# A three-part transformer block: the causal attention stage as one written-out pipeline over four batches

## The chip, the core and the metric

One core of a Trainium2 chip runs the whole program. The metric is device time in microseconds for one execution, from the first to the last instruction of the core and what lies around them. TensorE does the matrix products, VectorE (DVE in the rows) and ScalarE (ACT) read its results out of the PSUM banks, GpSimd (POOL) does row norms, and SyncE (SP) issues DMAs.

## The reference, cut to what matters

```
x = x + 0.5 * local_ffn(layernorm(x))
x = x + causal_attention(layernorm(x))
x = x + 0.5 * local_ffn(layernorm(x))

def causal_attention(r, W_Q, W_K, W_V, W_out, b_out):      # r: 4 x 1024 x 128, 16 heads of 64
    q, k, v = r @ W_Q, r @ W_K, r @ W_V
    s = where(key after query, -1e6, q k^T / 8)
    return (softmax(s) v) W_out summed over heads, + b_out
```

Everything is float32. Products that need full precision but run in the faster rounded form (fp32r) are written as three products of two-part numbers: high x high, high x low, low x high (`PARTS`).

## The kernel before, in words

Stages 1 and 3 (`pe_stack`, `act_stack`, `dve_stack`, `pool_stack`, `sp_stack`) are written out in full, unit after unit; stage 2 is `pe_causal`, `act_causal`, `dve_causal`, `pool_causal` and `sp_causal` (lines 912 to 1465). Each engine has its own program, in an order written out by hand, and semaphores join them.

Stage 2 goes over 4 batches and, in each, over 8 pairs of heads. The function `causal` (line 932) drives every engine: a hardware loop over batches holds `start`, pair 0, a hardware loop over three couples of pairs (1 and 2, 3 and 4, 5 and 6), pair 7, and `flush`. So the pipeline fills and drains once per batch. In the causal part of TensorE's program:

- `start` (L1030) waits until the last exponentials and the last z of the batch before are done, transposes the 8 tiles of the normed x (xn) into ps_qk, waits for its two rounded parts (ScalarE L1162 high, VectorE L1268 low), and makes q, k (`project`, groups 0 to 3) and v (groups 4 and 5) of pair 0.
- `pair_body` (L1050) works through 8 query tiles i. For each: `scores(n, i)` (L962, L969) into ps_qk and ps_s, one bank pair per head; `turn(n, i, h)` (L979) transposes the exponentials of head h into ps_v and ps_t; `values(n, i)` (L995) multiplies with v into ps_z. Tile 7 of a pair is turned and valued inside the next pair (`tail`). `spread_inverses` (L1004) and `project_out` (L1011) finish half a pair, and the q, k (L1020, three rounded matmuls of 512 columns) and v (L1025, four float32 products of 128 columns, each run as two matmuls) of the next pair are made in between (`ahead`), all through the one bank ps_w.
- VectorE takes row maxima (L1278), every other evacuation of the turned exponentials from ps_v (`evacuate`, L1235), the low parts of q and k (`q_rest`, L1225), the copy of v (`v_out`, L1240), 1/sum (L1246, L1249), z (L1256) and the addition to x (`x_add`, L1263). ScalarE takes the exponentials (L1171), the evacuations from ps_t (L1147), the high parts of q and k (`q_out`, L1153) and the spread inverses (`spread_out`, L1158).
- `scores(n, i)` with i from 4 on waits for all exponentials of tile i - 1, since it uses the same banks; for i of 2 and 3 it waits for tile i - 2 and its own bank.
- SP copies the product matrix m of a pair from m_sb to m_cur (L1456, L1463), because an address with the loop's number is not used for weights. GpSimd makes xn of the next batch (L1361) as soon as the turned one is out, and adds the output bias (L1365).

The waits in the loops count with register values, as `1 + UNITS * n`, where n is the number of the pair over all batches.

Of the kernel before, what the change touches and what calls it, by code (L numbers as in the profile page):

```python
# [33 lines left out]
def build_program(nc, x_in, wq_t, wk_t, wv, w_out, b_out, wqkv, qk_scale, wo, ln_g, ln_b,  # L34
# [20 lines left out]
    with ExitStack() as ctx:  # L55
# [77 lines left out]
        xn_t = sb("xn_t", [P, T * P], at=causal)  # L133
        m_sb = sb("m_sb", [P, 2, APAIRS, 2, P], F32R, at=causal)
        wv_sb = sb("wv_sb", [P, AH * ADH], at=causal)
        wout_sb = sb("wout_sb", [P, APAIRS, P], at=causal)

# [4 lines left out]
        m_cur = sb("m_cur", [P, 2, 2, 2, P], F32R, at=causal)  # L142
        va = sb("va", [P, 2, T, P], at=causal)
        ca_p = sb("ca_p", [P, 2, 2, T * P], at=causal)
# [8 lines left out]
        def bank(name, n=1):  # L153
# [13 lines left out]
        wqk_loaded, heads_loaded = sem("wqk_loaded"), sem("heads_loaded")  # L167
# [13 lines left out]
            m_made m_hi m_lo m_copied ca_stats ca_aggr ca_veps ca_rstd ca_xn ca_bias  # L181
            ca_turned ca_xn_hi ca_xn_lo ca_xn_t ca_proj ca_q_hi ca_q_ready ca_v_ready
# [267 lines left out]
        def act_stack(act, p):  # L450
# [28 lines left out]
            for s in range(-1, SLOTS):  # L479
# [94 lines left out]
                if p == 0 and s == NU + 4:  # L574
                    heads_out()

# [78 lines left out]
        def dve_stack(dve, p):  # L655
# [3 lines left out]
            for s in range(-1, SLOTS):  # L659
# [163 lines left out]
                if p == 0 and s == NU + 4:  # L823
                    heads_rest()
                if k == 1 and i + 2 < T:
                    enter_stats(dve, p, i + 2)
# [99 lines left out]
        def start_bank(g):  # L926

            return (ps_s[:, 0:BANK], ps_s[:, BANK:2 * BANK], ps_v, ps_t, ps_w, ps_z)[g]
# [3 lines left out]
        def causal(eng, start, pair_body, flush):  # L932

            with eng.Fori(0, B) as b:
                start(b, APAIRS * b)
                pair_body(b, 0, APAIRS * b, 0, True, False)
                with eng.Fori(0, (APAIRS - 2) // 2) as j:
                    pair_body(b, 2 * j + 1, APAIRS * b + 2 * j + 1, 1, True, True)
                    pair_body(b, 2 * j + 2, APAIRS * b + 2 * j + 2, 0, True, True)
                pair_body(b, APAIRS - 1, APAIRS * b + APAIRS - 1, 1, False, True)  # L940
                flush(b, APAIRS * b + APAIRS)

        def pe_causal(pe):
            pe.wait_ge(S["y2_done"], NT)

            def scores(n, par, i, tail):
                if i == 0:
                    pe.wait_ge(S["ca_q_ready"], 4 * n + 4)
                if i >= HALF:
# [35 lines left out]
            def values(n, par, i):  # L985
# [3 lines left out]
                if i == 0:  # L989
                    pe.wait_ge(S["ca_v_ready"], 2 * n + 2)  # L990
                if i % HALF == 0:
                    pe.wait_ge(S["ca_z_ready"], 1 + 2 * n + i // HALF)
                for kt in range(i + 1):
                    for h in range(2):
                        mm = pe.matmul(ps_z[W * h:W * h + W, P * (i % HALF):P * (i % HALF) + P],  # L995
                                       va[:, par, kt, W * h:W * h + W], ca_pt[:, i % 2, h, kt, :],
# [18 lines left out]
            def project(n, pair, par, g, dst=ps_w):  # L1015
                if g == 0:
                    pe.wait_ge(S["m_copied"], 16 * n + 16)
                if g < 4:
                    for m, (part_m, part_x) in enumerate(PARTS):
                        mm = pe.matmul(dst[:, 0:BANK], m_cur[:, par, g // 2, part_m, :],  # L1020
                                       xn_parts[:, part_x, BANK * (g % 2):BANK * (g % 2) + BANK],
                                       start=(m == 0), stop=(m == len(PARTS) - 1))
                else:
                    for kt in range(GROUP * (g - 4), GROUP * (g - 3)):
                        mm = pe.matmul(dst[:, P * (kt % GROUP):P * (kt % GROUP) + P],  # L1025
                                       xn_t[:, P * kt:P * kt + P],
                                       wv_sb[:, bass.ds(pair * P, P)], start=True, stop=True)
                mm.then_inc(S["ca_proj"], 1)

            def start(b, n):  # L1030

                pe.wait_ge(S["ca_exp"], 1 + UNITS * n)
                pe.wait_ge(S["ca_z_ready"], 1 + 2 * n)
                pe.wait_ge(S["ca_xn"], b + 1)
                for t in range(T):
# [3 lines left out]
                pe.wait_ge(S["ca_xn_lo"], b + 1)  # L1039
                pe.wait_ge(S["ca_pt_dve"], 1 + EV * n)  # L1040
                pe.wait_ge(S["ca_pt_act"], 1 + EV * n)
                for g in range(4):
                    project(n, 0, 0, g, start_bank(g))
                pe.wait_ge(S["ca_xn_t"], b + 1)
                pe.wait_ge(S["ca_x_added"], 1 + 2 * n)
                pe.wait_ge(heads_loaded, 16 * 2)
                for g in (4, 5):
                    project(n, 0, 0, g, start_bank(g))

            def pair_body(b, pair, n, par, ahead, tail):  # L1050
                nxt = (n + 1, pair + 1, 1 - par)
# [11 lines left out]
                if tail:  # L1063
                    values(n - 1, 1 - par, T - 1)
                    pe.wait_ge(S["ca_v_ready"], 2 * n + 2)
# [5 lines left out]
                values(n, par, 0)  # L1071
                if tail:
                    project_out(n - 1, pair - 1, 1)
# [3 lines left out]
                values(n, par, 1)  # L1077
                if ahead:
                    if tail:
                        pe.wait_ge(S["ca_x_added"], 1 + 2 * n)  # L1080
                    else:
                        pe.wait_ge(S["ca_v_ready"], 2 * n + 2)
                    project(*nxt, 0)
# [4 lines left out]
                values(n, par, 2)  # L1088
                if ahead:
                    pe.wait_ge(S["ca_q_ready"], 4 * n + 5)  # L1090
                    project(*nxt, 1)
# [3 lines left out]
                values(n, par, 3)  # L1095
# [6 lines left out]
                if ahead:  # L1102
                    pe.wait_ge(S["ca_rt_ready"], 2 * n + 1)
                    project(*nxt, 2)
# [3 lines left out]
                values(n, par, 4)  # L1108
                if ahead:
                    pe.wait_ge(S["ca_q_ready"], 4 * n + 7)  # L1110
                project_out(n, pair, 0)
                turn(n, 5, 1)
                if ahead:
                    pe.wait_ge(S["ca_x_added"], 1 + 2 * n + 1)
                    project(*nxt, 3)
# [3 lines left out]
                values(n, par, 5)  # L1119
                if ahead:  # L1120
# [3 lines left out]
                if ahead:  # L1124
                    pe.wait_ge(S["ca_v_ready"], 2 * n + 3)
                    project(*nxt, 5)

            def flush(b, n):
                for h in range(2):
                    turn(n - 1, T - 1, h)  # L1130
                values(n - 1, 1, T - 2)
                values(n - 1, 1, T - 1)
                pe.wait_ge(S["ca_x_added"], 1 + 2 * n - 1)
                spread_inverses(n - 1, 1)
                project_out(n - 1, APAIRS - 1, 1)
# [3 lines left out]
        def act_causal(act):  # L1139
# [10 lines left out]
            def q_out(n, par, g, src=ps_w):  # L1150

                act.wait_ge(S["ca_proj"], 1 + 6 * n + g + 1)
# [7 lines left out]
            def start(b, n):  # L1160
                act.wait_ge(S["ca_turned"], 1 + b + 1)
                sc.copy(xn_parts[:, 0, :], ps_qk[:, :]).then_inc(S["ca_xn_hi"], 1)  # L1162
                act.wait_ge(S["ca_xn_lo"], b + 1)
                sc.copy(xn_t[:, :], ps_qk[:, :]).then_inc(S["ca_xn_t"], 1)
                for g in range(4):
                    q_out(n, 0, g, start_bank(g))
# [8 lines left out]
            def pair_body(b, pair, n, par, ahead, tail):  # L1175
# [3 lines left out]
                exponential(n, par, 0, 1)  # L1179
# [440 lines left out]
```

## Time and profile before

| | |
|---|---|
| median of 3 runs | 2759.46 us (2758.84 to 2761.29) |
| the profiled execution | 2753.93 us, span 2750.5 us |
| mean granted TensorE clock | 0.980 of full speed |
| stage 1, by the first transpose of stage 2 | to 746.1 us |
| batches of stage 2, by the cast of x (L1162) | from 748.1, the last from 1707.6 us |
| instructions | 70345 |

The profile of one execution is read by its page (busy shares, the chain that ended last), by windows (busy time of each engine between two times), by waits (who waited for whom, in total), and by a timeline (instructions in order of time, alike ones merged). A timeline row gives the start, the length from the first start to the last end, the engine, the line of the kernel, the operation, output and inputs, shapes, the count, and in brackets the idle time before it and who ended it. Matmuls overlap: the time that a group costs is read from its start to the start of the next, not from its length. PEld is the weight load of a matmul, which runs beside other matmuls.

### The profile page before, as it was taken

Reading aid. Unit: us, or ns where it says so; the run is one execution under the profiler, and the core shown is the slowest. Engines: PE = TensorE matmul, PEld = TensorE weight load, DVE = VectorE, ACT = ScalarE, POOL = GpSimd, SP = SyncE. Lnnn points to the kernel's source line nnn. Section 1 sums busy time; section 2 is a strip of 40 time slices with the busy share of each in tenths; the row PEclk is TensorE's granted clock in tenths of the full one; section 3 lists DMA queues with packets and bytes.
Section 4 is the critical chain, followed back from the end, with each engine's and each line's share of the span. In section 5 each row is a group of like instructions: output and inputs, shape, how many; then the busy total and the mean of one; then the engine's idle time right before and its main releaser. Section 6 shows DMA issues by size and latency. Waiting matters only on the chain.

```text
span 2750.5 us, 70345 instructions
## 1 busy us (share of the span) xinstructions
PE 2518.7 (92%) x27016; PEld 2016.2 (73%) x27016; DVE 1975.0 (72%) x3380; ACT 1715.8 (62%) x4821; POOL 1177.3 (43%) x732
## 2 busy tenths in 40 slices
PE   6899999999699997999989998999968999999997
PEld 5677877777577776777767776777757778778775
DVE  7788878888466665666656665666668888788884
ACT  4677778777555554555545554555536777877875
POOL 7888777888400001000010000000049888778882
PEclk8999999999999999999999999999979999999999
DMA  5111111111100000000000000000001111111111
GB/s 132 31 30 36 29 35 32 32 32 35 46 9 8 8 1 14 9 4 8 1 14 9 8 4 10 9 8 8 1 7 32 32 32 33 34 31 40 40 40 26
DMA packets 82205, 65.29 MB, mean 24 GB/s; under 512 B 39389, under 2 KB 64777, under 8 KB 81929
## 3 DMA queue, kind: packets, MB, share of 16 engines
q1 hardware_dynamic: 81929, 61.57, 9.3%
q8 instruction: 178, 2.92, 0.5%
q14 instruction: 98, 0.80, 0.1%
HBM read 10.17 MB, written 2.10 MB: 4 GB/s over the span
## 4 chain that ended last, share of the span: by engine, by line
PE 67%; DVE 11%; issue 8%; ACT 8%; DMA 3%; POOL 2%; SPq 1%; DVEq 0%; POOLq 0%; ACTq 0%
PE ps_z L995 8%; PE ps_qk L962 7%; PE ps_v L981 5%; PE ps_z L344 4%; PE ps_qk L249 3%; PE ps_s L321 3%; PE ps_z L295 3%; PE ps_w L1020 3%; PE ps_t L361 3%; DMA h<-y 3%; PE ps_w L1011 3%; PE ps_v L249 3%; DVE ca_nmax L1278 2%; PE ps_w L1025 2%; PE ps_t L331 2%
## 5 line engine op out<-in xcount | busy, mean ns | idle before, releaser
L855 POOL TENSOR_TENSOR rn<-ss,minus_half 128x16 f32<-128x16 f32 x128 | 377.9, 2952 | 88.5 <-DVE ss L704 80.4
L505 ACT ACTIVATE probs<-ps_s,nmax 128x128 f32<-128x128 f32 x1024 | 364.1, 381 | 41.4 <-DVE nmax L715 40.7
L1147 ACT COPY ca_pt<-ps_t 128x128 f32<-128x128 f32 (+3 forms) x384 | 163.8, 427 | 330.6 <-PE ps_t L981 330.2
L849 POOL TENSOR_TENSOR t<-t 128x1024 f32<-128x1024 f32 x128 | 303.9, 2374 | 75.6 <-DVE t L692 73.2
L995 PE MATMUL ps_z<-ca_pt,va 128*64 128x128 f32 x4608 | 307.2, 278 | 0.0
L1361 POOL TENSOR_SCALAR xn<-x,ca_mv,ca_rstd 128x128 f32<-128x128 f32 x24 | 18.7, 788 | 621.2 <-PE ps_qk L1036 621.2
L962 PE MATMUL ps_qk<-qm 64*128 64x512 f32 (+2 forms) x1152 | 278.0, 367 | 5.8 <-ACT ca_p L1171 5.8
L962 PE MATMUL ps_s<-qm 64*128 64x512 f32 (+2 forms) x1152 | 277.9, 366 | 0.0
L995 PEld LDWEIGHTS ps_z<-ca_pt,va 128*64 128x64 f32 x4608 | 246.3, 136 | 42.2 <-issue 37.5
L644 POOL TENSOR_TENSOR ln_ve<-ln_mv,eps_t 128x4 f32<-128x4 f32 x16 | 3.3, 204 | 629.4 <-DVE ln_mv L628 629.4
L1171 ACT ACTIVATE ca_p<-ps_qk,ca_nmax 128x128 f32<-128x128 f32 (+7 forms) x256 | 190.5, 744 | 114.9 <-DVE ca_nmax L1278 111.8
L1235 DVE COPY ca_pt<-ps_v 128x512 f32<-128x512 f32 (+3 forms) x384 | 236.9, 617 | 31.8 <-PE ps_v L981 29.3
L1278 DVE TENSOR_REDUCE ca_nmax<-ps_qk 128x1 f32<-128x128 f32 (+7 forms) x256 | 193.2, 755 | 86.4 <-PE ps_s L969 73.4
L981 PE MATMUL ps_v<-ident,ca_p 128*128 128x128 f32 x1344 | 227.6, 286 | 26.0 <-DVE ca_pt L1235 25.9
L859 POOL TENSOR_TENSOR t<-t,rn 128x1024 f32<-128x1024 f32 x128 | 244.0, 1906 | 10.0
L962 PEld LDWEIGHTS ps_qk<-qm 64*128 64x128 f32 x1152 | 184.5, 185 | 82.4 <-issue 38.2
L505 ACT ACTIVATION_READ_ACCUMULATOR probs<-ps_s,nmax 128x1 f32 x1024 | 224.2, 219 | 0.0
L981 PEld LDWEIGHTS ps_v<-ident,ca_p 128*128 128x128 f32 x1344 | 144.6, 141 | 70.9 <-DVE ca_pt L1235 45.8
L1278 DVE TENSOR_REDUCE ca_nmax<-ps_s 128x1 f32<-128x128 f32 (+7 forms) x256 | 191.5, 748 | 0.0
L496 ACT COPY probs_t<-ps_t 128x512 f32<-128x512 f32 x128 | 75.2, 588 | 183.2 <-PE ps_t L331 183.2
L1171 ACT ACTIVATE ca_p<-ps_s,ca_nmax 128x128 f32<-128x128 f32 (+7 forms) x256 | 189.2, 739 | 0.0
L962 PEld LDWEIGHTS ps_s<-qm 64*128 64x128 f32 x1152 | 184.4, 185 | 1.8
(196 smaller groups left out, 6803.3 us busy)
## 6 DMA issues: line engine op xcount, KB each, us to landing
v_mix<-v_cur SPq DMA_DIRECT2D x248, 128.0 KB, 2.4
m_cur<-m_sb SPq DMA_DIRECT2D x32, 256.0 KB, 2.5
h<-y SPq DMA_DIRECT2D x30, 128.0 KB
h<-y SPq DMA_DIRECT2D x30, 127.0 KB
result<-x SPq DMA_DIRECT2D x8, 256.0 KB, 2.6
x<-in_x_in SPq DMA_DIRECT2D x4, 448.0 KB, 7.6
cos_t<-in_rot_cos SPq DMA_DIRECT2D x2, 512.0 KB, 6.4
sin_t<-in_rot_sin SPq DMA_DIRECT2D x2, 512.0 KB, 7.8
```

What stands on the lines that cost most here:

```text
L249: mm = pe.matmul(dst, (h_hi, h_lo)[part_h][:, i % 2, b, 0:P], (wqkv_hi, wqkv_lo)[part_w][:, lay, cols], start=(n == 0), stop=(n == len(PAR ...
L505: e = sc.activation(probs[:, h, :], ps_s[:, P * h:P * h + P], ACT.Exp, bias=nmax[:, v % 2, h:h + 1], accum_out=rsum[:, v % 2, h:h + 1])
L849: g.tensor_tensor(t1[:, s % 2, :, :, :], t1[:, s % 2, :, :, :], t2[:, :, :, :], ALU.add)\
L855: g.tensor_tensor(rn[:, :], ss[:, :], minus_half[:, :], ALU.pow).then_inc(S["powered"], 1)
L859: g.tensor_tensor(t1[:, s % 2, :, :, :], t1[:, s % 2, :, :, :], r.broadcast_to([P, 2, HEADS, DH]), ALU.mult).then_inc(S["scaled"], 1)
L962: pe.matmul((ps_qk, ps_s)[h][:, at + c0:at + c1], qm[r, par, 0, part_q, P * i:P * i + P], qm[r, par, 1, part_k, c0:c1], start=(m == 0), st ...
L981: mm = pe.transpose(dst[:, P * (kt % GROUP):P * (kt % GROUP) + P], ca_p[:, i % 2, h, P * kt:P * kt + P], ident[:])
L995: mm = pe.matmul(ps_z[W * h:W * h + W, P * (i % HALF):P * (i % HALF) + P], va[:, par, kt, W * h:W * h + W], ca_pt[:, i % 2, h, kt, :], sta ...
L1147: sc.copy(ca_pt[:, i % 2, h, GROUP * g:k1, :], ps_t[:, 0:P * (k1 - GROUP * g)])\
L1171: sc.activation(ca_p[:, i % 2, h, 0:keys], (ps_qk, ps_s)[h][:, at:at + keys], ACT.Exp, bias=ca_nmax[:, par, i, h:h + 1], accum_out=ca_rsum ...
L1235: v.tensor_copy(ca_pt[:, i % 2, h, GROUP * g:k1, :], ps_v[:, 0:P * (k1 - GROUP * g)])\
L1278: v.tensor_reduce(ca_nmax[:, par, i, h:h + 1], (ps_qk, ps_s)[h][:, at:at + keys], AX.X, ALU.max, negate=True).then_inc(S["ca_max"], 1)
```

## The change

The loops over batches and pairs are gone: 32 pairs are written out in one pipeline, with one `start` at the front and one `flush` at the end, and every wait counts with a constant. The x of the next batch is turned in pair 6 of a batch, in two halves through ps_w, in the places where other pairs make v. v is made for two pairs at once ("couple") in four quarters of six rounded matmuls of 256 columns, two quarters per pair; wv gets two parts (wv_hi, wv_lo) at the end of stage 1. For the couple at the front of a batch, two quarters are made in pair 7 before and two in pair 0. m is read from m_sb without the copies. In a pair, some steps change places on TensorE, ScalarE and VectorE. `v_later(n)` names the couple and the first of the two quarters that pair n makes at its end, `v_finish(n)` the couple whose last two quarters it makes at its front, `enters(n)` the batch whose x it turns; `enter_out` and `enter_rest` take the high part (ScalarE) and the low part (VectorE) of half an x out of ps_w. At the front, quarters 2 and 3 of the first couple go into the banks of ps_qk, and the first scores wait for all four copies. `sp_causal` is gone.

```diff
         def causal(eng, start, pair_body, flush):
-            with eng.Fori(0, B) as b:
-                start(b, APAIRS * b)
...
-                flush(b, APAIRS * b + APAIRS)
+            start()
+            for n in range(LAST + 1):
+                pair_body(n, n % APAIRS, n % 2)
+            flush(LAST)
+        def v_later(n):
+            couple = n // 2 + 1
+            if n % APAIRS < APAIRS - 2:
+                return couple, 2 * (n % 2)
+            return (couple, 0) if n % APAIRS == APAIRS - 1 and n < LAST else None
+        def v_finish(n):
+            return n // 2 if n and n % APAIRS == 0 else None
+        def enters(n):
+            return n // APAIRS + 1 if n % APAIRS == APAIRS - 2 and n < LAST - 1 else None
@@ TensorE @@
+            def project_v(couple, g, dst=ps_w):
+                pairs = couple % (APAIRS // 2)
+                for kt in range(2 * g, 2 * g + 2):
+                    for m, (part_x, part_w) in enumerate(PARTS):
+                        mm = pe.matmul(dst[:, 2 * P * (kt % 2):2 * P * (kt % 2) + 2 * P],
+                                       xn_parts[:, part_x, P * kt:P * kt + P],
+                                       (wv_hi, wv_lo)[part_w][:, 2 * P * pairs:2 * P * pairs + 2 * P],
+                                       start=(m == 0), stop=(m == len(PARTS) - 1))
+                mm.then_inc(S["ca_v_made"], 1)
+            def turn_next(b, c):
+                pe.wait_ge(S["ca_xn"], b + 1)
+                for t in range(GROUP * c, GROUP * c + GROUP):
+                    mm = pe.transpose(ps_w[:, P * (t % GROUP):P * (t % GROUP) + P], xn[:, t, :], ident[:])
+                mm.then_inc(S["ca_turned"], 1)
             def start():
...
+                for g in range(4):
+                    project_v(0, g, start_bank(4 + g))
@@ TensorE, pair_body @@
                 scores(n, par, 0, tail)
                 scores(n, par, 1, tail)
+                if finish is not None:
+                    pe.wait_ge(S["ca_v_ready"], 4 * finish + 2)
+                    project_v(finish, 2)
                 if tail:
                     turn(n - 1, T - 1, 0)
+                    values(n - 1, T - 2)
                     turn(n - 1, T - 1, 1)
-                    values(n - 1, 1 - par, T - 2)
+                if finish is not None:
+                    pe.wait_ge(S["ca_v_ready"], 4 * finish + 3)
+                    project_v(finish, 3)
...
                 turn(n, 5, 0)
-                values(n, par, 4)
                 if ahead:
                     pe.wait_ge(S["ca_q_ready"], 4 * n + 7)
                 project_out(n, pair, 0)
+                values(n, 4)
                 turn(n, 5, 1)
...
                 turn(n, 6, 0)
                 values(n, 5)
-                    project(*nxt, 4)
+                if later:
+                    pe.wait_ge(S["ca_q_ready"], 4 * n + 8)
+                    project_v(later[0], later[1])
+                if enter:
+                    pe.wait_ge(S["ca_q_ready"], 4 * n + 8)
+                    turn_next(enter, 0)
                 turn(n, 6, 1)
-                    project(*nxt, 5)
+                if later:
+                    pe.wait_ge(S["ca_v_ready"], 4 * later[0] + later[1] + 1)
+                    project_v(later[0], later[1] + 1)
+                if enter:
+                    pe.wait_ge(S["ca_xn_lo"], 2 * enter)
+                    turn_next(enter, 1)
@@ ScalarE, pair_body @@
                 exponential(n, par, 0, 1)
+                exponential(n, par, 1, 0)
                 if tail:
                     evacuate(n - 1, T - 1, 1)
-                exponential(n, par, 1, 0)
                 exponential(n, par, 1, 1)
...
                     evacuate(n, i - 1, 0)
                     exponential(n, par, i, 0)
-                    exponential(n, par, i, 1)
                     if i == 5:
                         spread_out(n, 0)
+                    if i == 7 and enter:
+                        enter_out(enter, 0)
+                    exponential(n, par, i, 1)
                     evacuate(n, i - 1, 1)
...
+                if enter:
+                    enter_out(enter, 1)
@@ VectorE, pair_body @@
                 row_max(n, par, 0, 0)
                 row_max(n, par, 0, 1)
+                if finish is not None:
+                    v_out(finish, 2)
...
                 row_max(n, par, 5, 0)
+                evacuate(n, 4, 0)
                 row_max(n, par, 5, 1)
-                evacuate(n, 4, 0)
                 z_out(n, 0)
...
                 evacuate(n, 6, 0)
+                if later:
+                    v_out(later[0], later[1])
+                if enter:
+                    enter_rest(enter, 0)
                 evacuate(n, 6, 1)
...
@@ end of stage 1, slot NU + 5 @@
+                    act.wait_ge(wv_loaded, 16)
+                    sc.copy(wv_hi[:, :], wv_raw).then_inc(S["wv_hi"], 1)
+                    dve.wait_ge(S["wv_hi"], 1)
+                    v.tensor_tensor(wv_lo[:, :], wv_raw, wv_hi[:, :], ALU.subtract).then_inc(S["wv_lo"], 1)
```

## Rows read from the trace of the kernel before

**Rows 1.** The page: busy time by engine; the chain that ended last, by engine.
```profile
PE 2518.7 (92%) x27016; PEld 2016.2 (73%) x27016; DVE 1975.0 (72%) x3380; ACT 1715.8 (62%) x4821; POOL 1177.3 (43%) x732
...
PE 67%; DVE 11%; issue 8%; ACT 8%; DMA 3%; POOL 2%; SPq 1%; DVEq 0%; POOLq 0%; ACTq 0%
```
**Rows 2.** Windows: length, busy us (count) of PE, PEld, DVE, ACT, POOL; granted clock.
```profile
1198.07:1235.98 37.91, 37.03 (x373) 28.66 (x373) 25.62 (x42) 20.50 (x50) 0.00 (x0) 1.00 0.02 7
1062.77:1072.50 9.73, 4.94 (x14) 3.69 (x15) 1.63 (x2) 2.62 (x3) 5.26 (x7) 0.50 0.02 4
0.00:700.00 700.00, 632.78 (x7292) 520.80 (x7293) 564.68 (x1000) 509.74 (x1569) 573.03 (x352) 0.98 0.18 42
```
**Rows 3.** Instructions of tile xn_parts: duration ns min/median/max, first and last start.
```profile
L1162 ACT CAST xn_parts<-ps_qk x4: 1013/1013/1014, 748.1 to 1707.6; 128x1024 fp32r<-128x1024 f32 x4
L1268 DVE TENSOR_TENSOR xn_parts<-ps_qk,xn_parts x4: 1224/1225/1225, 749.2 to 1708.6; 128x1024 fp32r<-128x1024 f32 x4
```
**Rows 4.** Timeline of TensorE at the seam between batches 0 and 1.
```profile
1062.77 0.47 PE L1036 MATMUL ps_qk<-ident,xn 128*128 128x128 f32 x1 [3.39 <-issue]
1065.38 1.76 PE L1036 MATMUL ps_qk<-ident,xn 128*128 128x128 f32 x7 [2.14 <-issue]
1069.78 2.92 PE L1020 MATMUL ps_s<-xn_parts,m_cur 128*128 128x512 f32 x6 [2.64 <-DVE xn_parts L1268]
```
**Rows 5.** Waits of the pair 1198.07 to 1235.98: us in total, times, longest.
```profile
PEld ps_v L981 <- DVE ca_pt L1235: 1.1, 2, 0.6
...
PE ps_v L981 <- DVE ca_pt L1235: 0.6, 2, 0.3
...
PEld ps_w L1020 <- ACT ca_rt L1158: 0.4, 1, 0.4
PEld ps_w L1020 <- DVE x L1263: 0.4, 1, 0.4
```
**Rows 6.** Timeline of TensorE in the same pair.
```profile
1202.11 0.96 PE L1020 MATMUL ps_w<-xn_parts,m_cur 128*128 128x512 f32 x3
1203.00 0.50 PE L962 MATMUL ps_qk<-qm 64*128 64x512 f32 x1
...
1219.33 0.97 PEld L1025 LDWEIGHTS ps_w<-wv_sb,xn_t 128*128 128x128 f32 x8 [0.17 <-issue]
1219.33 1.16 PE L1025 MATMUL ps_w<-wv_sb,xn_t 128*128 x8
...
1220.32 0.60 PE L981 MATMUL ps_v<-ident,ca_p 128*128 128x128 f32 x4
...
1222.58 0.28 PE L962 MATMUL ps_qk<-qm 64*128 64x256 f32 x1
...
1222.70 0.27 PE L962 MATMUL ps_qk<-qm 64*128 64x256 f32 x1
...
1224.07 0.60 PE L981 MATMUL ps_t<-ident,ca_p 128*128 128x128 f32 x4
1225.02 0.66 PE L981 MATMUL ps_v<-ident,ca_p 128*128 128x128 f32 x4 [0.35 <-DVE ca_pt L1235]
1225.51 0.60 PE L981 MATMUL ps_t<-ident,ca_p 128*128 128x128 f32 x4
1226.04 1.75 PE L995 MATMUL ps_z<-ca_pt,va 128*64 128x128 f32 x28
```
**Rows 7.** Timeline of ScalarE and VectorE in the same pair.
```profile
1202.70 0.20 ACT L1171 ACTIVATION_READ_ACCUMULATOR ca_p<-ps_s,ca_nmax 128x1 f32 x1
...
1206.25 0.68 DVE L1235 COPY ca_pt<-ps_v 128x512 f32<-128x512 f32 x1
...
1206.40 0.89 ACT L1171 ACTIVATE ca_p<-ps_s,ca_nmax 128x768 f32<-128x768 f32 x1
...
1207.27 0.58 ACT L1158 COPY ca_rt<-ps_w 128x512 f32<-128x512 f32 x1
```
**Rows 8.** Waits of TensorE from 0 to 745 us: matmuls that waited for issue.
```profile
PE ps_s L313 <- issue: 1.0, 4, 0.5
```

More of the change, by code:

```diff
@@ L140, in build_program @@
         ca_pt = sb("ca_pt", [P, 2, 2, T, P], at=causal)
-        m_cur = sb("m_cur", [P, 2, 2, 2, P], F32R, at=causal)
-        va = sb("va", [P, 2, T, P], at=causal)
-        ca_p = sb("ca_p", [P, 2, 2, T * P], at=causal)
+        va = sb("va", [P, 2, T, 2 * P], at=causal)
         ca_nmax = sb("ca_nmax", [P, 2, T, 2], at=causal)
@@ L926, in start_bank, with v_asked @@
         def start_bank(g):
-            return (ps_s[:, 0:BANK], ps_s[:, BANK:2 * BANK], ps_v, ps_t, ps_w, ps_z)[g]
+            return (ps_s[:, 0:BANK], ps_s[:, BANK:2 * BANK], ps_v, ps_t, ps_w, ps_z,
+                    ps_qk[:, 0:BANK], ps_qk[:, BANK:2 * BANK])[g]
         EV = groups_before(T) // 2
         def causal(eng, start, pair_body, flush):
-            with eng.Fori(0, B) as b:
-                start(b, APAIRS * b)
[L936 to L940, printed above, removed]
-                flush(b, APAIRS * b + APAIRS)
+            start()
+            for n in range(LAST + 1):
+                pair_body(n, n % APAIRS, n % 2)
+            flush(LAST)
+        LAST = APAIRS * B - 1
+        def v_later(n):
[7 more added lines that the diff above has]
+            return n // APAIRS + 1 if n % APAIRS == APAIRS - 2 and n < LAST - 1 else None
+        def v_asked(n):
+            return sum(2 for m in range(n) if v_later(m)) + 4 + sum(2 for m in range(n + 1) if v_finish(m) is not None)
         def pe_causal(pe):
@@ L983, in turn, with values @@
                     mm.then_inc(S["ca_pt"], 1)
-            def values(n, par, i):
+            def values(n, i):
+                pair = n % APAIRS
                 k = groups_before(i + 1)
@@ L1013, in project_out @@
                 mm.then_inc(S["ca_o"], 1)
[L1015 to L1021, printed above, removed]
-                                       start=(m == 0), stop=(m == len(PARTS) - 1))
[L1023 to L1028, printed above, removed]
@@ L1030, in start, with project @@
-            def start(b, n):
-                pe.wait_ge(S["ca_exp"], 1 + UNITS * n)
-                pe.wait_ge(S["ca_z_ready"], 1 + 2 * n)
-                pe.wait_ge(S["ca_xn"], b + 1)
+            def project(pair, g, dst=ps_w):
+                for m, (part_m, part_x) in enumerate(PARTS):
+                    mm = pe.matmul(dst[:, 0:BANK], m_sb[:, g // 2, pair, part_m, :],
+                                   xn_parts[:, part_x, BANK * (g % 2):BANK * (g % 2) + BANK],
+                                   start=(m == 0), stop=(m == len(PARTS) - 1))
+                mm.then_inc(S["ca_proj"], 1)
@@ L1070, in pair_body @@
                 turn(n, 1, 1)
-                values(n, par, 0)
+                values(n, 0)
                 if tail:
-                    project_out(n - 1, pair - 1, 1)
+                    project_out(n - 1, (pair - 1) % APAIRS, 1)
                 turn(n, 2, 0)
                 turn(n, 2, 1)
-                values(n, par, 1)
+                values(n, 1)
                 if ahead:
@@ L1256, in z_out, with x_add @@
                 v.tensor_tensor(ca_z[:, :], ps_z[:, :], ca_rt[:, :], ALU.mult).then_inc(S["ca_z_ready"], 1)
-            def x_add(b, n, half):
+            def x_add(n, half):
+                b = n // APAIRS
                 dve.wait_ge(S["ca_o"], 2 * n + half + 1)
```

183 lines of the change are left out of this document (94 added, 89 removed).

## The prediction

> **What bounds the kernel now.** I read the page's busy shares and its chain of waits first: TensorE is busy for 92% of the span and carries 67% of the chain [rows 1]. The kernel is bound by TensorE unless a stage says otherwise. The change lies in the causal stage, so next I read that stage by windows of one pair. One pair, from the start of one projection to the same of the next, takes 37.91 us, with TensorE busy for 37.03 of them at a granted clock of 1.00 (2.4 GHz), VectorE for 25.62 and ScalarE for 20.50 [rows 2]. So a steady pair is TensorE's own time plus about 0.88 us in which it stands still. Last I read the seam between two batches. The cast of the turned x comes once per batch, at 748.1 us first and 1707.6 us last of four [rows 3]: a batch takes (1707.6 - 748.1)/3 = 319.83 us. Eight steady pairs are 8 x 37.91 = 303.3 us. So 16.5 us of each batch are the seam: the flush, the turning of x, the first projections, and a pair 0 and a pair 7 without neighbours. The timeline there shows TensorE standing for 3.39 and 2.14 us around the first transpose with no releaser, then 2.64 us for VectorE's remainder of x [rows 4]. After so much standing the granted clock is 0.50 (1.2 GHz) for 9.73 us [rows 2], and the first six product matmuls take 2.92 us [rows 4] where three take 0.89 in a steady pair (1202.11 to 1203.00) [rows 6].
>
> **The change, part by part.** The sum is made against the profiled execution, 2753.93 us (span 2750.5); the median of the runs is 2759.46, 5.5 us above it, and I carry the difference over to the median.
>
> 1. *Seams.* Three of the four go: the outer loop ends and restarts three times between batches. Removed: 3 x 16.5 = 49.5 us. Added per seam: eight transposes of xn in pair 6, in two groups; four of them take 0.53 us from start to next start (1225.51 to 1226.04) [rows 6]. They stand where two calls of the v projection would, and those two calls move into pair 0 of the next batch. So a seam adds just 2 x 0.53 = 1.1 us to TensorE. Waits that it adds: ScalarE's copy of the first half goes between exponential (7,0) and (7,1), and exponential (7,1) is what the next pair's first scores wait for. I followed this by start times: the copy follows the transposes, exponential (7,1) ends some 1.2 us later than now, and TensorE, which also waits for VectorE's first remainder before the second four transposes, arrives about then. Taken: nothing; both ends: 0 to 1.2 us, the 1.2 from the wait for one 1.01 to 1.22 us cast or subtraction of that width [rows 3]. VectorE's and ScalarE's second half delays the row maxima of pair 7, whose first user is covered by turn(7) and values(6). Sum: -49.5 + 3.3 = -46.2 us.
>
> 2. *Orders inside a pair.* Four stalls are addressed. The waits of one pair name them: the transposes wait 0.6 us in two places for VectorE's copies of ca_pt, and the weight loads wait 1.1 us there, 0.4 us for ScalarE's ca_rt and 0.4 us for VectorE's addition to x [rows 5]. After the change values(6) stands between the two turns of tile 7, so the copy that releases ps_v is long done. evacuate(4,0) stands before row_max(5,1), so the second turn of tile 4 finds ps_v free. spread_out stands before exponential (5,1), so project 2 finds ca_rt. project_out stands before values(4), so x_add is done when project 3 wants ps_w. What a stall is worth: the two groups of four transposes for tile 7 start 0.95 us apart (1224.07 to 1225.02) where the same work without a wait takes 0.53 (1225.51 to 1226.04) [rows 6]: 0.42 us lost for 0.35 us of idle, 1.2 times. With the same factor the 0.88 us of a pair are 1.06. What is late next: exponential (5,1), now behind spread_out and behind one more copy on VectorE. ScalarE starts spread_out at 1207.27 now, behind exponential (5,1) at 1206.40 and its 0.89 us; the copy that VectorE moves ahead takes 0.68 [rows 7]. In the new order exponential (5,1) ends near 1208.3, and scores(6), which waits for it, would start near 1208.3 by TensorE's own time: a margin of nothing, so I take 0.06 off. Taken: 1.0 us per pair, 31 pairs (the last has no successor): -31 us. Ends: 0 (other waits take their place, first rival) and 31 x 1.2 = 37 us.
>
> 3. *v for two pairs in rounded products.* Before, a call is four float32 products that run as eight matmuls: 0.99 us to the next start (1219.33 to 1220.32). After, a call is six rounded matmuls of 256 columns. The sum of columns is that of a q or k projection (3 x 512), which takes 0.89 us, and 256-column rounded matmuls of the scores start 0.12 us apart (1222.58 to 1222.70), so six take 0.1 + 6 x 0.12 = 0.82 [rows 6]. Taken 0.84, a gain of 0.15 a call, 62 calls outside the start: -9.3 us. Ends: -0.20 x 62 = -12.4, and the second rival. These matmuls load 128 x 128 weights each time; that these hide is seen in the same place: eight weight loads fill 0.97 us beside the eight matmuls of L1025 [rows 6], so they run at one per 0.12 us. The row just named speaks against it.
>
> 4. *Start.* Four v calls instead of two before pair 0, and the first scores wait for the last copy, since two of the calls use the banks of the scores: 2 x 0.84 + 0.68 (one more copy, [rows 7]) = +2.4 us, once. The copy of xn_t goes, but it lay beside TensorE's projections.
>
> 5. *Split of wv.* A cast and a subtraction of 128 x 1024 near the end of the first stage, 1.01 and 1.22 us [rows 3]. They run while TensorE widens the last tile; the gates after them wait for the Gelu that comes later. Taken 0, at most +2.2 where that cover is gone.
>
> 6. *Loops and DMAs.* 32 copies of m into m_cur and their issues leave SP's queue; no row of TensorE's waits names them. Taken 0; ends 0 and -1. Written-out code is at issue in the third rival.
>
> Sum: -46.2 - 31 - 9.3 + 2.4 = -84.1 us. 2753.93 - 84.1 = 2669.8 for the profiled execution, **2675 us** for the median. Its own range: seams -3 (their added transposes hidden too) to +4, orders -6 to +10 (a third of them lost), v -3 to +4, loops -1, split +2: 2675 - 13 to 2675 + 20, 2662 to 2695.
>
> **Rivals.**
>
> *The order edits give nothing.* Exponential (5,1) becomes late by what the other stalls gave, or each stall moves to the next bank. For: the margin at scores(6) is nil, and scores(5), at 1203.00 [rows 6], already starts within 0.1 us of the end of the exponential that it waits for, 1202.70 + 0.20 [rows 7]. Against: VectorE and ScalarE stand for over 12 us of a pair [rows 2], and the four stalls lie at four places, of which only one borders on that exponential. Time: 2675 + 31 = 2706. Chance 0.12.
>
> *Weight loads of the v products are exposed.* Then a matmul costs a load of 0.97/8 = 0.12 us on top of 0.12, a call 0.1 + 6 x 0.24 = 1.54 us, 0.70 more than taken: 62 x 0.70 = 43 us, 2718. Against: the L1025 loads above. Chance 0.05. By the page's rule named above it would be this time.
>
> *Slower: written-out code does not arrive in time.* Place: TensorE's instruction stream, 373 matmuls and as many weight loads per pair [rows 2], each executed once and never again. Price: the only jump that shows is the seam, 3.39 + 2.14 = 5.5 us [rows 4]. One such stall per pair is 32 x 5.5 = 176 us: 2851. It decides from 84/32 = 2.6 us per pair. Against: the first stage is written out already and issues 7292 matmuls in 700 us [rows 2], 10.4 per us, more than the 9.8 of a pair, with 1.0 us of idle on matmuls put down to issue [rows 8]. Chance 0.03.
>
> **How the numbers follow.** Forecast 0.80, rivals 0.12, 0.05 and 0.03. A measurement of this kernel can tell about 0.2%, 5.5 us, from no change. Forecast and the first two rivals are all faster by more; "same" needs the third rival at its threshold, 0.01, and slower is the rest of it, 0.03: faster 0.96. The range runs from 2662 to 2706, the first rival's time, and leaves out the second and third rivals and some of the forecast's tails.
>
> **What would show it.** A pair of 36.6 us (37.91 - 1.0 - 2 x 0.15) between equal places, with no wait of L981 for ca_pt and none of project 2 for ca_rt; batches of eight such pairs plus 1 us, no transposes on ps_qk after the first batch, no issue idle at the seam and the upper clock level all through; v calls of 0.84 us. Wrong, if scores(6) waits for ca_p by more than 0.1 us, if v calls take over 1.0 us, if the first scores of pair 7 wait for ca_p by over 1 us, or if issue idle shows on TensorE every few pairs.

## The result and the profile after

The changed kernel takes 2659.43 us (median of 4 runs, 2657.90 to 2662.28) against 2759.16 us for the kernel before beside it (4 runs): ratio 0.9644, 95% interval 0.963 to 0.9657. The gain is 99.7 us, where 84 was forecast; the time lies under the lower end of the forecast's range, 2662 to 2706 us. Profiled execution against profiled execution it is 2753.93 - 2660.27 = 93.7 us.

The page of the kernel after: span, busy time by engine, and the chain by engine.
```profile
span 2658.3 us, 66734 instructions
...
PE 2483.4 (93%) x26888; PEld 1998.2 (75%) x26888; DVE 1975.8 (74%) x3384; ACT 1712.2 (64%) x4821; POOL 1178.1 (44%) x732
...
PE 77%; DVE 8%; ACT 7%; issue 4%; DMA 3%; POOL 1%; SPq 1%; POOLq 0%; DVEq 0%; ACTq 0%
```
Beside [rows 1], TensorE's share of the chain rose from 67 to 77% and "issue" fell from 8 to 4%.

Windows of the kernel after, columns as in [rows 2]: one steady pair, then a stretch of the start.
```profile
1180.32:1216.49 36.17, 36.04 (x370) 28.28 (x369) 25.62 (x43) 20.50 (x51) 0.00 (x0) 1.00 0.01 2
...
763.67:767.39 3.72, 3.72 (x22) 2.17 (x22) 1.33 (x4) 2.26 (x9) 0.00 (x0) 0.54 0.01 2
```
A steady pair takes 36.17 us instead of 37.91, and TensorE stands still for 0.13 of them instead of 0.88. Its busy time fell as well, from 37.03 to 36.04. The second window is taken up again with the control run.

The clearest ruler is the first inverse spread of each pair (L1004 before, L1031 after). From this to the next pair's is one interval. Timeline of TensorE in the kernel after, three of them around a change of batch:
```profile
1031.92 0.66 PE L1031 MATMUL ps_w<-ident,ca_rinv 128*128 128x128 f32 x4
...
1069.59 0.66 PE L1031 MATMUL ps_w<-ident,ca_rinv 128*128 128x128 f32 x4
...
1178.09 0.66 PE L1031 MATMUL ps_w<-ident,ca_rinv 128*128 128x128 f32 x4
```
1031.92 to 1069.59 is the interval with the change of batch, 37.67 us; from 1069.59 to 1178.09 there are three steady ones, 36.17 each. So a seam now costs 1.50 us, where 16.5 stood before. From pair 0 to pair 31 the 31 intervals took 1223.79 us before and take 1123.82 now: 99.97 less, where the forecast's first three terms have 86.5. That is the larger part of what it missed.

Timeline of TensorE in one pair of the kernel after, the places that the edits touch:
```profile
1190.41 0.38 PE L1053 MATMUL ps_w<-wv_hi,xn_parts 128*128 128x256 f32 x1
...
1191.24 0.63 PE L1007 MATMUL ps_v<-ident,ca_p 128*128 128x128 f32 x4
...
1194.29 0.66 PE L1007 MATMUL ps_v<-ident,ca_p 128*128 128x128 f32 x4
1194.79 0.60 PE L1007 MATMUL ps_t<-ident,ca_p 128*128 128x128 f32 x4
1195.32 1.75 PE L1022 MATMUL ps_z<-ca_pt,va 128*64 128x128 f32 x28
1197.00 0.66 PE L1007 MATMUL ps_v<-ident,ca_p 128*128 128x128 f32 x4
...
1214.26 0.66 PE L1031 MATMUL ps_w<-ident,ca_rinv 128*128 128x128 f32 x4
1214.76 0.60 PE L1007 MATMUL ps_v<-ident,ca_p 128*128 128x128 f32 x4
1215.19 0.27 PE L1007 MATMUL ps_t<-ident,ca_p 128*128 128x128 f32 x1
1215.59 0.96 PE L1044 MATMUL ps_w<-xn_parts,m_sb 128*128 128x512 f32 x3
1216.49 0.49 PE L988 MATMUL ps_qk<-qm 64*128 64x512 f32 x1
...
1218.04 0.66 PE L1007 MATMUL ps_v<-ident,ca_p 128*128 128x128 f32 x4
...
1218.75 1.06 PE L1038 MATMUL ps_w<-wout_sb,ca_z 128*128 128x128 f32 x8
1219.73 1.31 PE L1022 MATMUL ps_z<-ca_pt,va 128*64 128x128 f32 x20
1220.98 0.66 PE L1007 MATMUL ps_v<-ident,ca_p 128*128 128x128 f32 x4
1221.47 0.38 PE L1007 MATMUL ps_t<-ident,ca_p 128*128 128x128 f32 x2
1221.61 0.96 PE L1044 MATMUL ps_w<-xn_parts,m_sb 128*128 128x512 f32 x3
```
A call of v takes 0.83 us (1190.41 to 1191.24). The two turns of tile 7 now stand on either side of values(6), and neither waits; the first takes 1.03 us (1194.29 to 1195.32). Project 3 starts 0.63 us after the second turn of tile 5 (1220.98 to 1221.61). One stall is left that no row marks as a wait of TensorE: project 2 starts 0.83 us after its turn (1214.76 to 1215.59), with 0.13 us of idle before it (1215.19 + 0.27 = 1215.46, to 1215.59). That is all the idle time of the pair.

The same places in the kernel before, from its timeline:
```profile
1206.10 0.66 PE L1004 MATMUL ps_w<-ident,ca_rinv 128*128 128x128 f32 x4
1206.99 0.66 PE L981 MATMUL ps_v<-ident,ca_p 128*128 128x128 f32 x4 [0.23 <-DVE ca_pt L1235]
...
1207.91 0.96 PE L1020 MATMUL ps_w<-xn_parts,m_cur 128*128 128x512 f32 x3 [0.16 <-ACT ca_rt L1158]
...
1210.35 0.66 PE L981 MATMUL ps_v<-ident,ca_p 128*128 128x128 f32 x4
...
1213.39 0.60 PE L981 MATMUL ps_v<-ident,ca_p 128*128 128x128 f32 x4
1213.83 0.38 PE L981 MATMUL ps_t<-ident,ca_p 128*128 128x128 f32 x2
1214.33 0.96 PE L1020 MATMUL ps_w<-xn_parts,m_cur 128*128 128x512 f32 x3
```
There the second turn of tile 4 came 0.89 us after the spread (1206.10 to 1206.99) where it now comes after 0.50, and project 2 0.92 us after that turn where it now comes after 0.83. Project 3 came 0.94 us after the second turn of tile 5 (1213.39 to 1214.33): 0.31 us are lost. Yet the visible idle is just 0.12 (1213.83 + 0.38 = 1214.21, to 1214.33). In a run without a wait a row overlaps the next one (after: 1221.47 + 0.38 = 1221.85, and project 3 begins at 1221.61, 0.24 earlier). A wait eats that overlap before any idle shows, so the loss is idle plus overlap: 0.12 + 0.24 = 0.36 against 0.31 by starts. Another 0.10 us are lost just ahead of it: from the first turn of tile 5 to project 3 it took 3.98 us before (1210.35 to 1214.33) and takes 3.57 now (1218.04 to 1221.61), 0.41 less.

Waits of the kernel after in the same pair: weight loads and ScalarE.
```profile
PEld ps_qk L988 <- ACT ca_p L1225: 1.1, 3, 0.4
...
PEld ps_w L1044 <- ACT ca_rt L1210: 0.4, 1, 0.4
```
```profile
ACT ca_rt L1210 <- PE ps_w L1031: 0.3, 1, 0.3
```
The waits for ca_pt and for x in [rows 5] are gone; the one for ca_rt is not. ScalarE now stands ready 0.3 us before the spread arrives, so what keeps project 2 is that the spread itself comes late. The weight loads of scores(6) are among those that wait for ca_p, but it costs nothing: scores(6) starts 0.90 us after project 2 (1215.59 to 1216.49), and [rows 6] has 0.89 for such a step (1202.11 to 1203.00).

### The profile page after: what moved, and what is told of

Its sections match the earlier page's. It is cut to its first block, busy times and chain, and to the rows that moved or that the text cites. A ratio compares the mean times of both kernels' runs of the same rounds, so it can differ in the third digit from the quotient of the medians.

```text
span 2658.3 us, 66734 instructions
## 1 busy us (share of the span) xinstructions
PE 2483.4 (93%) x26888; PEld 1998.2 (75%) x26888; DVE 1975.8 (74%) x3384; ACT 1712.2 (64%) x4821; POOL 1178.1 (44%) x732
## 4 chain that ended last, share of the span: by engine, by line
PE 77%; DVE 8%; ACT 7%; issue 4%; DMA 3%; POOL 1%; SPq 1%; POOLq 0%; DVEq 0%; ACTq 0%
PE ps_z L1022 11%; PE ps_qk L988 9%; PE ps_v L1007 7%; PE ps_z L344 5%; PE ps_w L1044 4%; PE ps_t L1007 4%; PE ps_s L321 4%; PE ps_qk L249 3%; DMA h<-y 3%; PE ps_z L295 3%; PE ps_v L249 3%; PE ps_t L361 3%; PE ps_w L1038 2%; PE ps_t L331 2%; PE ps_w L1053 2%
## 5 line engine op out<-in xcount | busy, mean ns | idle before, releaser
L1344 DVE TENSOR_REDUCE ca_nmax<-ps_qk 128x1 f32<-128x128 f32 (+7 forms) x256 | 193.1, 754 | 30.1 <-PE ps_s L995 22.4
L344 PEld LDWEIGHTS ps_z<-v_mix,probs_t 128*64 128x64 f32 x2048 | 128.9, 138 | 77.1 <-issue 61.8
```

Source lines behind the costliest of these rows:

```text
L344: mm = pe.matmul(ps_z[W * w:W * w + W, DH * h:DH * h + DH], probs_t[:, slot(h), W * w:W * w + W], (v_mix, v_cur)[w][:, b, DH * h:DH * h + DH],
L1344: v.tensor_reduce(ca_nmax[:, par, i, h:h + 1], (ps_qk, ps_s)[h][:, at:at + keys], AX.X, ALU.max, negate=True).then_inc(S["ca_max"], 1)
```

## The experiments

Two theories of the missed 13.5 us (99.97 - 86.5) stood in the first four runs: **L**, the loss at each stall by the distance between starts, 0.41 (tile 7) + 0.48 (tile 4 and project 2) + 0.41 (project 3 and the turn ahead of it) = 1.30 us a pair, and **I**, the forecast's rule, idle x 1.2. "Pair" below is the steady interval between first spreads, "change" that with a change of batch. Times of a single run are named so. The expectations put L down to weight loads that cannot run ahead of a stall; what the runs test is the size of the loss, not that cause.

**All order edits undone** (x1).
```diff
-                    values(n - 1, T - 2)
                     turn(n - 1, T - 1, 1)
+                    values(n - 1, T - 2)
...
+                values(n, 4)
                 if ahead:
                     pe.wait_ge(S["ca_q_ready"], 4 * n + 7)
                 project_out(n, pair, 0)
-                values(n, 4)
...
-                exponential(n, par, 1, 0)
                 if tail:
                     evacuate(n - 1, T - 1, 1)
+                exponential(n, par, 1, 0)
...
-                    if i == 5:
-                        spread_out(n, 0)
...
                     exponential(n, par, i, 1)
+                    if i == 5:
+                        spread_out(n, 0)
...
-                evacuate(n, 4, 0)
                 row_max(n, par, 5, 1)
+                evacuate(n, 4, 0)
```

> The changed kernel with all three order edits taken back (values(6) behind both turns of tile 7, spread_out and evacuate(4,0) behind exponential (5,1) and row_max(5,1), project_out behind values(4)), the pipeline and the rounded v kept. Theory L, a stall costs its idle time and the weight loads that cannot run ahead of it: the pair goes from 36.17 to 36.17 + 0.41 + 0.48 + 0.41 = 37.47 us, 31 pairs +40 us, about 2700 us. Theory I, the prediction's own sizing, idle time times 1.2: 36.17 + 1.06 = 37.23 us, +33 us, about 2692. If the orders did nothing and the gain per pair came from written-out code: 36.2 us.

Two spreads in the timeline of that kernel:
```profile
1151.95 0.66 PE L1031 MATMUL ps_w<-ident,ca_rinv 128*128 128x128 f32 x4
...
1189.51 0.66 PE L1031 MATMUL ps_w<-ident,ca_rinv 128*128 128x128 f32 x4
...
1190.49 0.63 PE L1007 MATMUL ps_v<-ident,ca_p 128*128 128x128 f32 x4 [0.32 <-DVE ca_pt L1294]
```
Pair 37.56 us (1189.51 - 1151.95), 1.39 more than after; change 39.37. Time 2700.56 us (2 runs), ratio to before 0.9793 (0.9761 to 0.9825). The orders are worth 1.39 us a pair, and 44.0 us over the 31 intervals: they take 1167.86 us (774.56 to 1942.42) against 1123.82, as a change loses 1.70. L is right to 0.09 us, I (37.23) falls. The last row shows the stall back at the second turn of tile 4: 0.98 us from spread to turn instead of 0.50, with 0.32 of idle marked.

A window of that pair, columns as in [rows 2]:
```profile
1151.95:1189.51 37.56, 36.58 (x370) 28.30 (x369) 25.63 (x43) 20.45 (x51) 0.00 (x0) 1.00 0.01 1
```
TensorE stands still for 0.98 us of it, against 0.13 in the kernel after, and is busy for 36.58 against 36.04. So of the 1.39 us the idle time shows just 0.85; the other 0.54 is overlap of rows that the waits ate, and a busy time counts it as work.

**One order edit undone at a time** (x2: values(6) between the turns of tile 7; x3: spread_out and evacuate(4,0) early; x4: project_out ahead of values(4)); each diff is its part of the one above.

> The changed kernel with values(6) again behind both turns of tile 7 (and ScalarE's second copy of tile 7 again ahead of exponential (1,0)). Both theories: the second turn waits for VectorE's copy again, 0.41 us a pair (L) or 0.42 (I), pair 36.58 us, +13 us. If the stall just moves to another place: under 36.3.

> The changed kernel with spread_out again behind exponential (5,1) and evacuate(4,0) again behind row_max(5,1). L: 0.39 us at the second turn of tile 4 and 0.09 at project 2 come back, pair 36.65 us. I: 0.28 + 0.19 = 0.47, the same within what can be told in sum, but with the larger part at the turn under L (0.39 against 0.28). If exponential (5,1) took back the gain in the changed kernel: no more than 36.3.

> The changed kernel with project_out again behind values(4). This tells L from I: I gives what is left of the idle time, 0.14 x 1.2 = 0.17 us, pair 36.34 us (+5 us in all). L gives 0.41 us, pair 36.58 us (+13 us), because project 3 and the turn ahead of it start without their weights.

Successive spreads of x2, x3 and x4, from their timelines:
```profile
1169.43 0.66 PE L1031 MATMUL ps_w<-ident,ca_rinv 128*128 128x128 f32 x4
...
1206.12 0.66 PE L1031 MATMUL ps_w<-ident,ca_rinv 128*128 128x128 f32 x4
```
```profile
1166.77 0.66 PE L1031 MATMUL ps_w<-ident,ca_rinv 128*128 128x128 f32 x4
...
1203.43 0.66 PE L1031 MATMUL ps_w<-ident,ca_rinv 128*128 128x128 f32 x4
```
```profile
1167.44 0.66 PE L1031 MATMUL ps_w<-ident,ca_rinv 128*128 128x128 f32 x4
...
1204.01 0.66 PE L1031 MATMUL ps_w<-ident,ca_rinv 128*128 128x128 f32 x4
```
Pairs (typical over the run) 36.67, 36.65 and 36.59: +0.50, +0.48, +0.42, in sum 1.40 against the 1.39 of all together. So they add and don't interact. For x2 and x3 the theories lay too close to be told apart; x4 decides, with 0.42 where L has 0.41 and I 0.17. x2 came out 0.08 above both. Its row at the second turn of tile 7 shows why:
```profile
1163.64 0.63 PE L1007 MATMUL ps_v<-ident,ca_p 128*128 128x128 f32 x4 [0.44 <-DVE ca_pt L1294]
```
In this run the wait is 0.44 us instead of the 0.35 of the kernel before, and 0.44 + 0.07 of overlap make the 0.5. Times (one run each): 2677.04, 2673.01, 2675.80 us.

**v in one float32 product** (x5), everything else as after; it leaves the low parts of x and of wv out of v, whose products are taken from the high parts alone.
```diff
-                    for m, (part_x, part_w) in enumerate(PARTS):
-                        mm = pe.matmul(dst[:, 2 * P * (kt % 2):2 * P * (kt % 2) + 2 * P],
-                                       xn_parts[:, part_x, P * kt:P * kt + P],
...
+                    for c in range(2):
+                        mm = pe.matmul(dst[:, 2 * P * (kt % 2) + P * c:2 * P * (kt % 2) + P * c + P],
+                                       xn_parts[:, 0, P * kt:P * kt + P].bitcast(F32),
...
```

> The changed kernel with each v call as four float32 products of 128 columns again (of the high part of x and of wv alone: the low parts are left out of v). If the rounded form is what shortened the calls: a call 0.99 us against 0.83 and the pair 36.17 + 0.36 = 36.53 us, +11 us in all. If weight loads of the rounded calls were exposed and the gain lay elsewhere: no change or faster.

Pair 36.53 (+0.36), and 36.16 in pair 6, which makes no v; 2672.62 us (one run). So v is worth 0.36 us a pair, and 10.9 us over the 31 intervals (1134.70, from 776.82 to 1911.52, against 1123.82), where the forecast had 9.3.

**The loops alone written out** (x6): the kernel before, batch by batch with its own start and flush, its orders and its v, but with no loop in any engine.
```diff
-            with eng.Fori(0, B) as b:
+            for b in range(B):
...
-                with eng.Fori(0, (APAIRS - 2) // 2) as j:
+                for j in range((APAIRS - 2) // 2):
```

> The kernel before with its two loops of the causal stage written out, all else as it was: four starts, four flushes, copies of m, old orders. Theory S, written-out code only saves the stall at the jump: pairs stay at 37.91 us (within 0.05), each of three seams loses the 5.5 us of issue idle and with it some of the time at the lower clock, so 55.3 us between pair 7 and pair 0 become 45 to 50, total -17 to -30 us. If arithmetic on loop numbers cost time inside the pairs: pairs shorter by 0.08 or more. If written-out code arrives late: issue idle on TensorE inside pairs and pairs over 38 us.

Its seam between batches 0 and 1, timeline of TensorE, and a window of it:
```profile
1037.52 0.66 PE L1004 MATMUL ps_w<-ident,ca_rinv 128*128 128x128 f32 x4
...
1059.87 1.04 PE L1036 MATMUL ps_qk<-ident,xn 128*128 128x128 f32 x8
1063.27 1.67 PE L1020 MATMUL ps_s<-xn_parts,m_cur 128*128 128x512 f32 x6 [2.36 <-DVE xn_parts L1268]
...
1083.57 0.66 PE L1004 MATMUL ps_w<-ident,ca_rinv 128*128 128x128 f32 x4
```
```profile
1059.87:1070.00 10.13, 7.10 (x59) 5.94 (x57) 6.94 (x12) 5.28 (x11) 8.60 (x9) 1.00 0.15 52
```
The steady pair stays at 37.92 us: the rival of written-out code that comes late is refuted. The seam's interval falls from 55.3 to 46.05 us, 9.2 each. The 3.39 and 2.14 us without a releaser [rows 4] are gone, the granted clock is 1.00 (2.4 GHz) where [rows 2] has 0.50, and the six product matmuls take 1.67 us (row length) instead of 2.92. So of the 15.0 us that each seam lost by the change, 9.2 were the end and restart of the batch loop and the lower clock behind them; the other 5.8, by subtraction, went with the drain of the pipeline. The inner loop's jump back shows nothing of the kind: in the kernel before, the intervals that hold one (pair 2 to 3 and 4 to 5) take 37.89 to 37.93 us from first spread to first spread, as the steady ones without it do. Time 2726.74 us (2 runs), ratio 0.9888 (0.9852 to 0.9924), and the three seams make 27.7 of the 29.0 us that the median fell. The Trainium skill, page "Runtime: NRT & Kernel Launch", section "Instruction fetch mechanics", says that a taken branch whose target is not in the pages at hand must fetch it first; the stalls at the batch loop's jump agree, 5.5 us of them per seam, but that a fetch is what TensorE waited for there, and why it waits at this loop and not at the inner one, no run shows.

**Two quarters of v at the start instead of four** (x7), the others in pair 0 as in later batches; the first scores then no longer wait for copies of v.
```diff
-            return n // 2 if n and n % APAIRS == 0 else None
+            return n // 2 if n % APAIRS == 0 else None
...
-                for g in range(4):
+                for g in range(2):
                     project_v(0, g, start_bank(4 + g))
```

> The changed kernel with two quarters of the first couple's v at the start instead of four; the other two are made in pair 0, as at every later batch. The start, from the first transpose to the first spread of pair 0, took 30.1 us against 26.3 before the change. If two extra calls, a copy and the wait for it (then a stretch at the lower clock) are the cause: 28 us or less, since the two calls stay but no first scores wait for them. If the lower clock comes from the wait for exponentials after it: 29.5 to 30.

Start (first transpose to first spread) 27.61 us against 30.10 after and 26.29 before; 2657.54 us (one run). The sign is as expected, but the size can't be read off this run alone, as the control below shows.

**The first spread ahead of values(3)** (x8): an answer to the stall that is left.
```diff
                 turn(n, 4, 0)
-                values(n, 3)
                 if ahead:
                     pe.wait_ge(S["ca_q_ready"], 4 * n + 6)
...
                 spread_inverses(n, 0)
+                values(n, 3)
```

> The changed kernel with the first spread of inverses ahead of values(3), so that ScalarE's copy ca_rt is done earlier. In the changed kernel the weight load of project 2 still waits 0.37 us a pair for it. L: that wait and some 0.1 us on TensorE go, pair 36.05 to 36.1 us, -3 us in all. If exponential (5,1) then gates scores(6): 36.17 or more.

Timeline of TensorE at that place:
```profile
1211.93 0.60 PE L1031 MATMUL ps_w<-ident,ca_rinv 128*128 128x128 f32 x4
1212.46 1.09 PE L1022 MATMUL ps_z<-ca_pt,va 128*64 128x128 f32 x16
1213.48 0.66 PE L1007 MATMUL ps_v<-ident,ca_p 128*128 128x128 f32 x4
1213.97 0.27 PE L1007 MATMUL ps_t<-ident,ca_p 128*128 128x128 f32 x1
1214.00 0.94 PE L1044 MATMUL ps_w<-xn_parts,m_sb 128*128 128x512 f32 x3
```
Project 2 now starts 0.52 us after its turn (1213.48 to 1214.00) instead of 0.83, and the pair takes 35.85 us, 0.32 less: three times what was expected of it. The last of the four stalls was there all the time: 0.13 us of idle, too little for any row to mark, and 0.24 of overlap (1213.97 + 0.27 = 1214.24, to 1214.00) that it had eaten. 2651.93 us (one run).

**Both together** (x9), and **the kernel after again** as a control (x10), 4 runs each.

> The kernel after with two moves at once: the first inverse spread of a pair stands ahead of values(3), and the start makes two quarters of v instead of four (the other two then come in pair 0, as at every later batch). If each gain is where its own run showed it (the spread 0.32 us in each steady interval, the start 2.5 us once), they lie in different stretches and add: steady interval about 35.85 us, batch change about 37.4, start at most 27.6 us, and 31 x 0.32 + 2.5 = 12.4 us off the kernel after, less what two more quarters of v cost in pair 0 (about 1.7 us): about 2648 to 2650 us. If part of the spread's gain was luck of that run (its stage 1 and start stood otherwise), the steady interval comes back nearer 36.0 us and the time is 2652 to 2655.

> The kernel after itself, unchanged, as a control for the others of the day: steady interval 36.17 us, batch change 37.67, start 30.1 us, time 2657 to 2662 us. If the 4.9 us by which stage 1 and the offset between a profiled execution and the timed ones differ from the forecast belong to the change, first transpose and offset come out as in the profile of after shown (748.6 us and about 1 us); if they are spread between executions, one of the two moves by 2 us or more.

x9: pair 35.84, change 37.34, start 27.23; 2645.85 us, ratio to before 0.9609 (0.9590 to 0.9629). The control: pair 36.17, change 37.66, 2656.71 us, ratio 0.9643 (0.9627 to 0.9659). The medians differ by 10.9 us, as 12.4 - 1.7 = 10.7 expected, though the intervals of the ratios still touch. That it fits so well is in part luck: the 2.5 us expected of the start were read against an execution with a lower clock there, and the 1.7 us taken off for two quarters in pair 0 were in the measured start already. Profile against profile the intervals gave 10.3 us (1123.89 - 1113.61) and the start 0.9. Both kernels' times lie a little under what was expected of them (2648 to 2650 and 2657 to 2662). x9 is the fastest version found.

A window of the control, the same 22 matmuls of the start as in the second window of the kernel after:
```profile
758.24:760.56 2.32, 2.31 (x22) 1.41 (x23) 1.33 (x4) 1.85 (x8) 0.00 (x0) 1.00 0.01 4
```
Here they take 2.32 us at a granted clock of 1.00, where the shown execution of after has 3.72 at 0.54; the control's start is 28.17 us. Its first transpose comes at 743.6 us, and in other runs with the same first stage at up to 752.2. So both belong to the single execution, not to the change. Of the seven executions with this start and this v (after, x1 to x4, x8, x10), after, x2 and x4 have such a stretch at the lower clock and take 30.1 to 30.2 us for the start; the other four take 28.1 to 29.1. x7 and x9, with two quarters, lie below all of them.

## Why the prediction came out short, point by point

*Bound.* TensorE bounds the stage, as read. What was gained is the time in which it stood or was held back.

*Seams* (-46.2): measured 3 x (16.5 - 1.5) = 45.0. The added cost per seam is 1.50 us where 1.1 was taken; the 0.3 us wait for VectorE's first remainder of x (L1063, once in each of three changes) is within the bounds given. (The 1.2 us of that bound were read from casts and subtractions of 1024 columns [rows 3]; the halves of 512 take 0.59 us on ScalarE and 0.69 on VectorE in the kernel after.)

*Orders* (-31): **the step that failed**, its size. The order edits are worth 1.39 us a pair, 44.0 in all, beyond the upper end of 37, and the steady pair came to 36.17 us where 36.6 was forecast. The forecast took one stall's ratio of loss to idle, 1.2, and applied it to all idle. But a wait takes the overlap of two rows first, 0.07 to 0.24 us at the places measured here, and only then shows as idle. At tile 7, where the ratio was read, the overlap is the smallest, 0.07 (0.35 of idle, 0.42 lost); at the second turn of tile 4 it is 0.16 (0.23 of idle, 0.39 lost), at projects 2 and 3 it is 0.24. The short stalls were underpriced most. Two smaller readings within the step were off as well. The wait for ca_rt was said to go; it stayed, and project 2 gained only 0.09 us. Exponential (5,1) held the copy back before [rows 7]; with that out of the way, the turn ahead of project 2 comes 0.39 us earlier as well, and what is late is TensorE's own spread. x8 shows what was left there: another 0.32 us a pair. The 0.06 taken off for scores(6) was not needed: those scores start 0.90 us after project 2, where such a step takes 0.89 elsewhere.

*v* (-9.3): 0.83 us a call instead of the 0.84 taken, and 0.36 us a pair by x5, 10.9 us in all, beyond the 9.3 forecast and within its bounds.

The three measured terms, 45.0 + 44.0 + 10.9 = 99.9, make the 99.97 us of the intervals.

*Start* (+2.4): 30.10 - 26.29 = 3.8 in the profiled execution, of which 1.4 (3.72 - 2.32) is the stretch at the lower clock; 28.17 - 26.29 = 1.9 in the control. The term lies among the values of single executions; closer than that it can't be told.

*Split of wv and loops* (0 and 0): the first transpose came 2.5 us later in after and 2.5 earlier in the control. The ten executions with the split lie between 743.6 and 752.2 us, 746.9 in the mean, the two without it (before, x6) at 746.1 and 746.4. Nothing can be told from that; it stays open below 2 us.

*From profile to median.* The forecast carried 5.5 us over, from the profiled execution of before to its median. The kernel after has 0.8 the other way (2660.27 against 2659.43), and the runs of before that stood beside the experiments lay between 2752 and 2763 us. The offset was scatter. Of the 15.6 us between 2675 and 2659.4 it makes 6.3 (5.5 + 0.8); the other 9.3 are the 13.5 of the intervals less 1.4 at the start and 2.5 by which the first transpose came later, but for rounding. (What lies behind the first spread of pair 31 took 1.4 us longer in the profiled execution of after, and what lies outside the span 1.5 less: 2660.27 - 2658.3 against 2753.93 - 2750.5.)

*Rivals.* The first (the order edits give nothing) falls with x1. The second (weight loads exposed) falls with the calls of 0.83 us, where it had 1.54. The rows below show the loads beside the matmuls: the second load of a call starts at 1190.52, while the first matmul's row runs from 1190.41 to 1190.79. The rule that the forecast quoted from the Trainium skill's page "TensorE: Matmul & The Clock Gate", section "The mechanism", is not borne out for these loads of 128 x 128. The third falls with x6.

Timeline of the weight loads in the kernel after, the first two of a call of v:
```profile
1190.41 0.19 PEld L1053 LDWEIGHTS ps_w<-wv_hi,xn_parts 128*128 128x128 f32 x1 [0.17 <-issue]
1190.52 0.19 PEld L1053 LDWEIGHTS ps_w<-wv_lo,xn_parts 128*128 128x128 f32 x1
```

## What to carry to other kernels

Price a stall on a pipelined engine by the distance between starts, against the same work where it doesn't wait; idle alone misses the overlap that the wait eats first, and a stall that left 0.13 us of idle, marked by no row, cost 0.32 us in every pair here (x8). Before moving a copy up, see whether its engine or its input is late. Make the sum against several executions where there are several: one profiled execution can lie some us off the median for reasons of its own.

## What the runs showed that was not expected

The batch loop's end and restart cost more than its stall. TensorE stood for 5.5 us with no releaser, and the window of 9.7 us from the first transpose on, with 4.9 us of work in it, ran at half the clock (0.50). Written out (x6), the same seam took 9.2 us less, without that stall and at the upper clock. The inner loop's jumps back cost nothing that shows. And the start can run partly at the lower clock in one execution (3.72 us at 0.54) and not in another (2.32 us at 1.00) of the same kernel, after the same idle of 0.65 us for ca_p.
